# Early-fusion layer with routed attention experts: mask products read the contexts from PSUM, relative products change banks, ranks and placing move behind the outputs

## The diff under test

The copies to `cxs` and their semaphore `cx_ready` are gone: the mask products read PSUM banks 0 and 1 and wait for `pv_done`. The relative products go into the banks HB and GB, from which the turned queries have just been read. On TensorE `ranks` moves from before the expert outputs to behind them (its own bank is GB, so it waits for `rel_mid`), and on VectorE `place_rows` moves behind `add_attention`.

```diff
--- before.py
+++ after.py
@@ -241,7 +241,6 @@
         qmT = within("late", [128, TOP, WIDE])
         spans = within("late", [128, TOP, 3, SPAN])
         bias = within("late", [128, TOP, 3, SEQ])
-        cxs = within("late", [128, TOP, PAIR])
         cme = within("late", [128, EA, PAIR])
         cmo = within("late", [128, EA // 2, PAIR])
         masks = sb("masks", [128, TOP, EA, PAIR], BF16)
@@ -426,7 +425,6 @@
         pt_done = sem("pt_done")
         pt_taken = sem("pt_taken")
         pv_done = sem("pv_done")
-        cx_ready = sem("cx_ready")
         cme_ready = sem("cme_ready")
         moa_done = sem("moa_done")
         x2_ready = sem("x2_ready")
@@ -965,12 +963,6 @@
                 if ahead:
                     act.wait_ge(km_done, at(act, n + 2))
                     nc.scalar.activation(kmT, PT[:, 0:PAIR], ACT.Identity, bias=kb[:, 0:1], scale=1.0).then_inc(km_ready, 1)
-                if now:
-                    for c in range(TOP):
-                        if c == 0 and (k is None or k >= 1):
-                            act.wait_ge(cme_ready, at(act, n * 2))
-                        act.wait_ge(pv_done, at(act, n * 2 + c + 1))
-                        nc.scalar.copy(cxs[:, c, :], banks[c][:, 0:PAIR]).then_inc(cx_ready, 1)
                 if ahead:
                     act.wait_ge(gt_done, at(act, n + 2))
                     if now:
@@ -987,7 +979,7 @@
                         act.wait_ge(rel_done, at(act, n * 2 + c + 3))
                         if now:
                             act.wait_ge(span_out[c], at(act, n * 16 + 16))
-                        nc.scalar.copy(spans[:, c, :, SIDE:SIDE + REL], banks[c][:, 0:3 * REL].rearrange("p (s r) -> p s r", s=3)).then_inc(rel_mid, 1)
+                        nc.scalar.copy(spans[:, c, :, SIDE:SIDE + REL], (HB, GB)[c][:, 0:3 * REL].rearrange("p (s r) -> p s r", s=3)).then_inc(rel_mid, 1)
                 if ahead2:
                     act.wait_ge(nbA_ready, at(act, n + 3))
                     if k is None or k >= -1:
@@ -1407,13 +1399,13 @@
             def masked(n, half, k):
 
                 if half == 0:
-                    wait_all(dve, (cx_ready, n * 2 + 2), (masks_in, n * 16 + 16))
+                    wait_all(dve, (pv_done, n * 2 + 2), (masks_in, n * 16 + 16))
                     if k is None or k >= 1:
                         dve.wait_ge(moa_done, at(dve, n * 1))
                 e = half * (EA // 2)
                 own = cme[:, e:e + EA // 2, :]
-                link(nc.vector.tensor_tensor(own, spread(cxs[:, 0, :], EA // 2), masks[:, 0, e:e + EA // 2, :], ALU.mult))
-                link(nc.vector.tensor_tensor(cmo, spread(cxs[:, 1, :], EA // 2), masks[:, 1, e:e + EA // 2, :], ALU.mult))
+                link(nc.vector.tensor_tensor(own, spread(banks[0][:, 0:PAIR], EA // 2), masks[:, 0, e:e + EA // 2, :], ALU.mult))
+                link(nc.vector.tensor_tensor(cmo, spread(banks[1][:, 0:PAIR], EA // 2), masks[:, 1, e:e + EA // 2, :], ALU.mult))
                 linked()
                 i = nc.vector.tensor_tensor(own, own, cmo, ALU.add)
                 if half == 0:
@@ -1511,10 +1503,10 @@
                     masked(n, 1, k)
                 if ahead:
                     take_values(n + 1)
+                if now:
+                    add_attention(n, par, k)
                 if late:
                     place_rows(n - 1, k)
-                if now:
-                    add_attention(n, par, k)
                 restart()
 
             every_step(dve, mixture_step)
@@ -1893,7 +1885,7 @@
 
                 pe.wait_ge(qt_ready, at(pe, n * 2 + c + 1))
                 for s in range(3):
-                    last = mm(banks[c][:, s * REL:(s + 1) * REL], qmT[:, c, s * 128:(s + 1) * 128], relT[:, :], start=True, stop=True)
+                    last = mm((HB, GB)[c][:, s * REL:(s + 1) * REL], qmT[:, c, s * 128:(s + 1) * 128], relT[:, :], start=True, stop=True)
                 last.then_inc(rel_done, 1)
 
             def mixture_step(n, par, k):
@@ -1995,11 +1987,7 @@
                     turn_queries(n + 1, 1)
                 if ahead:
                     for c in range(TOP):
-                        if now:
-                            pe.wait_ge(cx_ready, at(pe, n * 2 + c + 1))
                         relative(n + 1, c)
-                if late:
-                    ranks(n - 1)
                 if now:
                     pe.wait_ge(cme_ready, at(pe, n * 2 + 1))
                     for e in range(4):
@@ -2008,6 +1996,10 @@
                     for e in range(4, 8):
                         last = expert_outputs(n, e)
                     last.then_inc(moa_done, 1)
+                if late:
+                    if ahead:
+                        pe.wait_ge(rel_mid, n * 2 + 4)
+                    ranks(n - 1)
                 if ahead2:
                     pe.wait_ge(xn_ready, at(pe, n + 3))
                     for c in range(HALF):
```

## The computation

```python
gates = _topk_gates(x @ gate_w, KA)                       # KA = 2 of EA = 8
q = (jnp.einsum('bsd,edh->bseh', x, q_w) + q_b) * HD ** (-0.5)
k = x @ k_w + k_b
v = x @ v_w + v_b
scores = jnp.einsum('bqeh,bkh->beqk', q, k)
rel_s = jnp.einsum('bqeh,rh->beqr', q, rel_table)
rel_idx = jnp.clip(pos[None, :] - pos[:, None], -MAXP, MAXP) + MAXP
scores = scores + jnp.take_along_axis(rel_s, rel_idx[None, None], axis=-1)
p = jax.nn.softmax(scores, axis=-1)
ctx = jnp.einsum('beqk,bkh->bqeh', p, v)
out = jnp.einsum('bqeh,ehd,bqe->bqd', ctx, o_w, gates)
...
gates = _topk_gates(x @ gate_w, KF)                       # _moe_ffn: KF = 2 of EF = 16
h = jax.nn.relu(jnp.einsum('bsd,edh->bseh', x, w1) + b1)
out = jnp.einsum('bseh,ehd,bse->bsd', h, w2, gates)
```

## Baseline

| | before |
|---|---|
| median of 3 runs | 3506.21 us (3501.12 to 3517.81) |
| the profiled execution, time / span | 3501.35 us / 3499.5 us |
| mean granted TensorE clock | 0.923 |
| busy: PE / DVE / ACT / POOL | 2749.4 (79%) / 2435.5 (70%) / 1604.8 (46%) / 955.9 us (27%) |
| 4. chain that ended last, by engine | PE 17%, DMA 14%, DVE 10%, POOL 7%, issue 6% |

### One profiled run, no edit

One profiled execution on the slowest core, in us unless ns is written; L12 is line 12 of the kernel. 1 busy time (PEld: TensorE's weight loads), 2 busy tenths in 40 slices (PEclk: granted clock), 3 DMA queues, 4 the chain that ended last, 5 costly groups with the idle time before them and its releaser, 6 DMA issues.

```text
span 3499.5 us, 61147 instructions
## 1 busy us (share of the span) xinstructions
PE 2749.4 (79%) x20957; PEld 1886.5 (54%) x20957; DVE 2435.5 (70%) x6063; ACT 1604.8 (46%) x5581; POOL 955.9 (27%) x1063
## 2 busy tenths in 40 slices
PE   3668888888888888869999999999999983888000
PEld 2435555555555555546666666666666662666000
DVE  3558788887888878836777777777777765766333
ACT  2337666676766666623333333333333331777000
POOL 0000000000000000022333333333333332666777
PEclk9979999999999999979999999999999985999555
DMA  7110000110001100034444444444444441555555
GB/s 191 34 31 25 25 25 25 32 29 25 25 25 31 30 25 25 21 91 137 144 155 144 148 155 149 145 153 152 144 147 146 145 129 55 175 179 181 163 169 162
DMA packets 241954, 349.18 MB, mean 100 GB/s; under 512 B 40155, under 2 KB 202519, under 8 KB 237423
## 3 DMA queue, kind: packets, MB, share of 16 engines
q1 hardware_dynamic: 199151, 263.87, 24.6%
q0 software_dynamic: 39360, 79.55, 7.9%
q10 hardware_dynamic: 3136, 1.84, 0.2%
HBM read 189.13 MB, written 155.96 MB: 99 GB/s over the span
## 4 chain that ended last, share of the span: by engine, by line
PE 17%; DMA 14%; DVE 10%; POOL 7%; issue 6%; SPq 1%; ACT 1%; DVEq 0%; POOLq 0%
PE wide L1860 7%; DMA arena<-h_rows 6%; POOL arena L784 5%; DMA arena<-routed_rows,rowi 2%; DMA expert_queries<-arena 2%; POOL arena L752 2%; DMA arena<-expert_queries,qidx 2%; PE wide L1896 2%; DVE arena L1418 1%; DVE arena L1416 1%; DMA arena<-expert_rows,ypos_u 1%; DVE arena L1415 1%; PE bank_p L1867 1%; DVE stA L1430 1%; PE wide L2028 1%
## 5 line engine op out<-in xcount | busy, mean ns | idle before, releaser
L860 ACT ACTIVATE arena<-arena 128x165 f32<-128x165 f32 x1536 | 646.0, 424 | 225.9 <-DVE arena L1223 225.7
L1217 DVE TENSOR_TENSOR arena<-wide,decay 128x990 f32<-128x990 f32 x256 | 302.5, 1182 | 181.3 <-PE wide L1711 180.1
L703 POOL COPY arena<-arena 128x192 f32<-128x192 f32 x128 | 40.9, 351 | 1179.7 <-DVE arena L1239 1179.7
L1860 PE MATMUL wide<-ow,arena 128*110 128x256 f32 x1536 | 349.8, 385 | 8.8 <-DVE arena L1418 5.6
L1860 PEld LDWEIGHTS wide<-ow,arena 128*110 128x110 f32 x1536 | 267.1, 177 | 79.9 <-DVE arena L1418 17.5
L1223 DVE TENSOR_REDUCE arena<-arena 128x6 f32<-128x990 f32 x256 | 300.0, 1172 | 0.1
L860 ACT ACTIVATION_READ_ACCUMULATOR arena<-arena 128x1 f32 x1536 | 290.6, 189 | 0.0
L752 POOL DMA_INDIRECT arena<-expert_queries,qidx x192 | 199.9, 1041 | 191.2 <-DMA expert_queries<-arena 145.4
L1867 PE MATMUL bank_p<-qw,arena 128*110 128x512 f32 x384 | 201.0, 649 | 56.5 <-DVE arena L1317 56.5
L756 POOL TENSOR_TENSOR rsB<-veB,neghalf 110x3 f32<-110x3 f32 x32 | 49.0, 1531 | 616.5 <-DVE veB L1471 616.5
L784 POOL DMA_INDIRECT arena<-expert_rows,ypos_u x192 | 197.3, 1028 | 67.0 <-issue 54.8
(11 more groups left out here) (270 smaller groups left out, 6373.9 us busy)
## 6 DMA issues: line engine op xcount, KB each, us to landing
expert_queries<-arena SPq DMA_DIRECT2D x96, 440.0 KB
masks<-onehot_rows SPq DMA_DIRECT2D x32, 1320.0 KB, 8.0
rel_span<-arena SPq DMA_DIRECT2D x64, 493.5 KB, 3.8
expert_rows<-arena SPq DMA_DIRECT2D x180, 128.0 KB
arena<-h_rows SPq DMA_DIRECT2D x64, 330.0 KB
h_rows<-arena SPq DMA_DIRECT2D x32, 330.0 KB
arena<-rel_span SPq DMA_DIRECT2D x128, 82.5 KB
resid_rows<-resid SPq DMA_DIRECT2D x32, 330.0 KB
```

Of the source, the lines that this page charges most:

```text
L860: last = nc.scalar.activation(row, row, ACT.Exp, bias=lmax[:, place, 3 * (j % 2) + s:3 * (j % 2) + s + 1], scale=1.0, accum_out=sums[:, s, ...
L1217: nc.vector.tensor_tensor(lsc[:, place].rearrange("p s (h k) -> p h s k", h=2), both, same, ALU.mult).then_inc(ls_taken, 1)
L1860: i = mm(ACC[j // 2][0:TT, (j % 2) * D:(j % 2 + 1) * D], lhs(j), rhs, start=seq_start and j != 1, stop=last_, skip_group_check=True)
```

## A guess before measuring

Two chains bound the mixture step: the query gather with TensorE and VectorE work after it, and VectorE with the next rows' load. 3506 plus about 3 for late placing, other terms nothing, gave 3509 us, range 3490 to 3535.

## Timing with the edit

Run time went up by 0.66%.

The kernel after takes 3531.07 us against 3504.95 us before: ratio 1.0066, 95% interval 1.0044 to 1.0088, so 0.66% slower (medians of nine runs each). The profiled execution took 3531.07 us, with a span of 3529.3 us.

The account below looks back on a forecast made before the run.

Parts of the forecast that it names:

- Placing fits into VectorE's waits: On VectorE, placing's 2.04 us, moved behind the addition, fits waits of 0.79 and 1.21 us; 3 to 6 us slower.
- Only VectorE is touched by the late placing: The late placing was counted on VectorE alone, at 0.1 to 0.2 us per step over 28 steps.
- Reading the contexts from PSUM gains nothing: VectorE's first mask product can start about 0.45 us sooner, but the wait before clipping grows to about 2.5 us; no gain.
- The earlier start of the first four outputs wins nothing: On TensorE the ranks leave the outputs' way, but VectorE releases the last four outputs, so the earlier first half gains nothing.
- The way to the other side: Load or query products slip with VectorE; 2.04 us on each of 28 steps, 57 us, gives 3563; slower had 0.25.

## Review

### Why the prediction was right and wrong

The prediction added the change up to about 3 us: 3509 us, no change by half a per cent, range 3490 to 3535. The kernel took 3531 us, 0.66% longer, which lies in that range by luck: the late placing cost about 40 us where the sum had 3, and reading the contexts from PSUM gave back about 17 us where it had nothing. The main cause is that placing also releases the scatter of routed rows, GpSimd's indirect DMAs that write an earlier pair's rows to DRAM, which the prediction left out. The scatter then sends its rows while the second tile of queries is stored, the store lands later, and the gathers on GpSimd, which wait for it to fetch the picked heads' queries, begin 0.79 us later per step (they end 0.26 us later, since with PSUM reads they take 7.35 us instead of 7.88). Delaying the scatter alone in the kernel before, with nothing moved, cost 1.38% (3556.0 us against 3508.4); in the kernel after, moving the scatter behind the gathers took the loss away (3487.0 us, 0.58% under the kernel before).

- **Placing fits into VectorE's waits: held.** The prediction put placing's 2.04 us against waits of 0.79 and 1.21 us before the next loads and queries. Both waits vanished (over 1700 to 2950 us, 73.2 us in all before, 1.4 after), and the last add of the second query tile ends 14.03 us after the addition begins, before 14.12. With the scatter behind the gathers, placing behind the addition costs nothing that shows. One line was read wrongly on the way: the 2.11 us before the addition, in which placing was said to run, is what was left of VectorE's wait behind placing. With placing moved away that wait is 4.03 us (116.9 us over 29). Nothing in the sum rests on it.
- **Only VectorE is touched by the late placing: the step that failed.** `place_rows` ends by writing the row numbers that GpSimd's scatter waits for. Before, they came while GpSimd had other work; after, GpSimd waits for them 59.5 us in all, and the scatter ends at 14.45 us instead of 12.72, behind the start of the store at about 14. Between that store's start and the gathers 5.62 us pass on average, before 4.74. In one step the DMA engines moved 152 GB/s over 5.03 us there, against 125 GB/s over 3.94 us before: 765 KB instead of 493 KB, and of these GpSimd's queue, the scatter, had 0.26 MB instead of 0.03.
- **What the delay sets off: missing as well.** TensorE waits for the gathers before it turns the queries, 1.32 us per step instead of 0.43. In 16 of 26 steps, before in 5 of 25, it was then granted half its clock, so that the relative products behind took 2.4 to 2.8 us instead of 1.7. With the scatter behind the gathers TensorE comes to this wait as early (26.13 us after the addition, 26.07 in the kernel after), waits 0.43 us and has 5 slow steps of 25. Eight filling products per step ahead of that wait removed every such step and brought the kernel to 3519.0 us (ratio to before 1.0036, without them 1.0066). The intervals of the two ratios overlap a little; that no slow step was left is plain in the trace. So the clock carries roughly 11 us of the 40 that the late placing costs; that the later landing by itself carries the rest is what remains over, not a run of its own.
- **Reading the contexts from PSUM gains nothing: wrong.** The prediction saw the first mask product start sooner in front of a wait, and stopped there. With placing back in its old place the rest of the change is 0.54% faster than the kernel before (3491.6 us); with the contexts copied to SBUF again as well, that gain is gone (3506.2 us). The gain is on GpSimd: a gather beside a mask product with two SBUF operands took over 1.15 us in 90 of 251 cases, beside one with a PSUM operand in none of 303. Of those that began during such a product, 159 of 165 ended 0.82 us after it had ended. The Trainium skill, "SBUF — State Buffer", section "Who interferes with whom", says that a VectorE instruction with two SBUF inputs contends with a GpSimd instruction that reads SBUF, and that one with at most one SBUF input, outside the two-port modes, does not. The trace agrees: up to 2.30 us against 0.95.
- **The earlier start of the first four outputs wins nothing: held.** The ranks moved out of their way on TensorE, but the last four still begin 0.04 us after VectorE's third mask operation, and from the second copy of relative products to the end of the masks the kernel takes 5.72 us, before 5.73.
- **The way to the other side** was named as a slip of the load of the next rows or of the query products along with VectorE. Neither slipped, as VectorE no longer waits for either (0.4 and 1.0 us in all); the kernel is slower by another way.

The sum by the runs: the PSUM reads and banks, with placing in its old place, bring the kernel to 3491.6 us, and the late placing adds 39.5 us to 3531.1 (medians of runs from two sets, whose kernels before took 3508.4 and 3505.0 us). On the kernel before, the late placing alone costs more, 63.5 us (3571.9 against 3508.4), which fits late gathers that run into mask products from SBUF: from the first to the end of the last they take 8.15 us, 7.35 in the kernel after; there, 27 of 156 gathers took over 1.15 us, in the kernel after 1 of 156.

### What to carry to other kernels

Before an operation is moved, list every engine that waits for what it writes: here VectorE had room for the move to a tenth of a microsecond, and the loss came over the DMA engines, by a transfer that started 1.7 us later beside another that the chain waits for. Here a transfer that nobody needed soon did best behind the ones on the chain (3487.0 us). A short wait of TensorE also cost the clock of the work behind it in 16 of 26 steps. And an operand's place can matter to another engine, although the instruction itself takes as long as before.

### What the runs showed of the hardware

An indirect gather on GpSimd took 0.94 to 1.06 us with no mask operation of VectorE beside it. Of those that began during a VectorE product with two SBUF operands, 159 of 165 ended 0.82 us after that product and so took 1.13 to 2.30 us, while the product kept its 1.53 us. With one operand in PSUM the gathers beside the products took 0.95 us. With 1.32 us of idle time on average ahead of the turned queries (the transposes of what was gathered), TensorE was granted half its clock for the relative products in 16 of 26 steps; with 0.43 us in 5 of 25; with the idle time filled, in none of 25.
